# Self-attention's ring write moved from SyncE's queue to ScalarE's, in a relative-position attention layer

## Chip, cores and metric

The kernel runs on one NeuronCore of a Trainium2 chip. The metric is the device time of one launch in microseconds (us); the other cores of the chip take no part.

## What is computed

One decoder layer on x of shape (4, 1024, 256), with 16 heads of width 16, in three parts: self-attention with relative positions, cross-attention to 77 context tokens, and a mixture of eight experts. The change is in the first part, cut here to what matters:

```python
q, k, v = heads(w @ Wq.T), heads(w @ Wk.T), heads(w @ Wv.T)    # w = layernorm(x)
rp = heads(sin_rpe(Lq) @ Wr.T)                                 # 2*Lq - 1 relative positions
AC = einsum('bhid,bhjd->bhij', q + u_bias, k)
BD = rel_shift(einsum('bhid,hjd->bhij', q + v_bias, rp))       # row i is shifted by i columns
attn = softmax((AC + BD) * scale)
x = x + einsum('bhij,bhjd->bhid', attn, v)
```

The relative shift moves every row of BD by another number of columns, which is what the ring in DRAM is for.

## The kernel before, in words

`build_attention` works on 64 heads (4 batches of 16), each in 8 row tiles of 128 queries: 512 iterations of one pattern. All engines run the loop `steps`: `step(m, ...)` is for head m; in it the unshifted BD of head m is made, while the scores of head m-1 are finished, so that the two halves of the work are one head apart. The index `it` is the row tile.

The way of one row tile through the lines:

- PE, L516 (`unshifted`): matmuls of qv and rp into `pu`, 128x1152 in PSUM. `pu` has one buffer, so this waits until ScalarE has copied the tile before.
- ScalarE, L608: copies `pu` to the row buffer `ub`, which has two buffers (`it % 2`). At L607 it first waits until the ring write of two tiles earlier has landed, since that write reads the same half of `ub`.
- SyncE, L483 to L487: waits for the copy, then for the read of the same ring row by the head before, and issues the write of `ub[:, it % 2, :]` (576 KB) to `ring[it]` in DRAM.
- SyncE, L489 to L496: waits until row `r = (it + 3) % 8` of the ring has been written and until buffer `r % 4` of `bd` has been used up, and issues the read of that row with a skewed pattern (row pitch one element shorter), 512 KB into `bd`. This is the relative shift. The write of a row and its read are five iterations apart; the use of `bd` on VectorE comes three iterations after the read's issue.
- PE, L525 (`scores`): qu by kk into `pa`. VectorE, L632 (`total`): adds `pa` and `bd`, with a running minimum, into `sc`. ScalarE, L595 (`exponential`): exponential of `sc`.
- PE, L536: transposes of `sc`; VectorE, L623: copies of them to `pt`; PE, L552 and L558: the product with v and the combination; VectorE, L641 to L660: partial sums, and once a head the division and the addition to x.

ScalarE's order in an iteration is the exponential of tile it-1 of head m-1, then the copy of tile it of head m. SyncE's order is the write of tile it, then the read for tile it+3. PE's is transposes, unshifted, scores, combine, weighted.

GpSimd (POOL), L457 to L470, loads the operands qv, kk and qu of two heads at a time: 24 DMAs of 64 KB for 16 iterations, each into 16 partitions (`dst[g * DH:(g + 1) * DH, ...]`, L459), through a queue of its own.

Of the kernel before, what the change touches and what calls it, by code (L numbers as in the profile page):

```python
# [17 lines left out]
TPB = L // P  # L18
# [367 lines left out]
def build_attention(nc, t, d):  # L386

    ctx = ExitStack()
    with ctx:
        def sb(name, shape, dt):  # L390
            return ctx.enter_context(nc.sbuf_tensor(name, shape, dt))

        def sem(name):
            return t.ctx.enter_context(nc.semaphore(name))
# [5 lines left out]
        ub = sb("ub", [P, 2, UW], fp32)  # L400
# [18 lines left out]
        s_ub = sem("s_ub")  # L419
        s_wr = [sem(f"s_wr{i}") for i in range(TPB)]  # L420
        s_rd = [sem(f"s_rd{i}") for i in range(4)]
# [11 lines left out]
        s_fs = sem("s_fs")  # L433
        s_go = sem("s_go")
        s_sp = sem("s_sp")

        ring = d["ring"]

        def steps(eng, step):

            step(0, True, False, False)
            step(1, True, True, False)
            with eng.Fori(2, NH) as m:
                step(m, True, True, True)
            step(NH, False, True, True)

        with nc.Block() as block:
            @block.gpsimd  # L450
            def _(pool):
                nc.gpsimd.memset(qv[:, :, L:QW], 0.0).then_inc(s_pad, 1)
                nc.gpsimd.memset(vh[:, :, :], 0.0).then_inc(s_pad, 1)

                def load(dst, operand, two, side, s):

                    b, h = two // (H // 2), two % (H // 2)  # L457
                    for g, term in enumerate(TERMS):
                        pool.dma_start(dst[g * DH:(g + 1) * DH, bass.ds(two % 2 * 2, 2), 0:L],  # L459
                                       d["qsplit"][operand, term[side], bass.ds(h * 2 * DH, 2 * DH),  # L460
                                                   bass.ds(b * L, L)].rearrange("(a e) n -> e a n", e=DH)).then_inc(s, 16)
                load(qv, QV, 0, 0, s_qv)
                load(kk, KK, 0, 1, s_kq)
                load(qu, QU, 0, 0, s_kq)
                with pool.Fori(0, NH // 2 - 1) as two:
                    pool.wait_ge(s_u, two * 2 * TPB + 1)
                    load(qv, QV, two + 1, 0, s_qv)
                    pool.wait_ge(s_ac, two * 2 * TPB + 1)
                    load(kk, KK, two + 1, 1, s_kq)
                    load(qu, QU, two + 1, 0, s_kq)  # L470

            @block.sync
            def _(sp):
                sp.dma_start(sel[:, :], d["sel"]).then_inc(s_sel, 16)

                def step(m, ahead, main, tail):
                    for it in range(TPB):
                        r = (it + 3) % TPB
                        n = m - 1 if it + 3 < TPB else m
                        reads = it + 3 < TPB and main or it + 3 >= TPB and ahead  # L480
                        reused = reads and (it + 3 < TPB or main) and (type(n) is not int or n * TPB + r >= 4)
                        if ahead:
                            sp.wait_ge(s_ub, m * TPB + it + 1)  # L483
                            sp.sem_inc(s_sp, 1)
                            if main:
                                sp.wait_ge(s_rd[it % 4], (m * 2 - 1 + it // 4) * 16)
                            sp.dma_start(ring[it, :, :], ub[:, it % 2, :]).then_inc(s_wr[it], 16)  # L487
                        if reads:
                            sp.wait_ge(s_wr[r], (n + 1) * 16)  # L489
                            sp.sem_inc(s_sp, 1)  # L490
                            if reused:
                                sp.wait_ge(s_sc, n * TPB + r - 3)

                            skew = ring[r, :, :].rearrange("p w -> (p w)")[P - 1:P - 1 + P * (UW - 1)]
                            sp.dma_start(bd[:, r % 4, :],
                                         skew.rearrange("(p w) -> p w", p=P)[:, 0:L]).then_inc(s_rd[r % 4], 16)  # L496
                steps(sp, step)
# [93 lines left out]
            @block.scalar  # L591
            def _(act):
                def exponential(n, it):
                    act.wait_ge(s_sc, n * TPB + it + 1)
                    nc.scalar.activation(sc[:, it % 4, :], sc[:, it % 4, :], ACT.Exp, scale=-1.0,  # L595
                                         bias=mn[:, it % 4:it % 4 + 1]).then_inc(s_exp, 1)

                def step(m, ahead, main, tail):
                    for it in range(TPB):
                        if it >= 1 and main:  # L600
                            exponential(m - 1, it - 1)
                        if it == 0 and tail:
                            exponential(m - 2, TPB - 1)
                        if ahead:
                            act.wait_ge(s_u, m * TPB + it + 1)
                            if it >= 2 or main:
                                act.wait_ge(s_wr[(it - 2) % TPB], (m + (1 if it >= 2 else 0)) * 16)  # L607
                            nc.scalar.activation(ub[:, it % 2, :].rearrange("p (c n) -> p c n", c=3),  # L608
                                                 pu[:, :, 0:UB], ACT.Copy).then_inc(s_ub, 1)
                steps(act, step)  # L610
                exponential(NH - 1, TPB - 1)

# [1117 lines left out]
def build_program(nc, d):  # L1730
    t = Chip()
    t.ctx = ExitStack()
    with t.ctx:
        def sb(ctx, name, shape):
            return ctx.enter_context(nc.sbuf_tensor(name, shape, fp32))

        t.x = sb(t.ctx, "x_sb", [P, NT, D])
        t.ident = sb(t.ctx, "ident_sb", [P, P])
        t.s_ident = t.ctx.enter_context(nc.semaphore("s_ident"))
        t.s_rp = t.ctx.enter_context(nc.semaphore("s_rp"))  # L1740
        with ExitStack() as ctx:

            t.rp = ctx.enter_context(nc.sbuf_tensor("rp", [P, H, RW], bf16))
            t.vx = sb(ctx, "vx", [P, NT, H, VW])
            build_projections(nc, t, d)
            build_attention(nc, t, d)
        with ExitStack() as ctx:
            t.qT = sb(ctx, "qT_sb", [P, NT, KC, P])
            t.kbd = sb(ctx, "kbd", [P, KC, B, H // KC, S2])
            t.cv = sb(ctx, "cv", [S2, B, H, VW])  # L1750
            t.lncol = sb(ctx, "lncol_sb", [P, 4])
            build_cross_queries(nc, t, d)
            build_cross_attention(nc, t, d)
        build_experts(nc, t, d)
# [53 lines left out]
```

## Time and profile before

| | |
|---|---|
| median of 3 runs | 2970.45 us (2965.04 to 2970.76) |
| the profiled execution | 2957.52 us |
| its span, first to last instruction | 2955.8 us |
| busy share of the span | PE 83%, VectorE 71%, ScalarE 53%, POOL 18% |
| DMA, whole span | 670.46 MB, mean 227 GB/s |
| DMA queue q1 (SyncE's) | 188991 packets, 611.09 MB |
| DMA queue q0 (POOL's) | 26752 packets, 58.77 MB |

How to read it: a group of instructions shows busy time, the mean of one, and the idle time of its engine just before it with what ended that idle time. The DMA share is the mean busy share of the core's 16 DMA engines. For a DMA the issue is an instruction of its queue (SPq is SyncE's), and the landing is the time from the issue until all of its data has arrived. PEclk is TensorE's granted clock, in parts of full speed. Self-attention fills the span from about 230 to 1965 us; before it lie the projections, behind it cross-attention and the experts.

### The profile page before, as it was taken

What the parts mean: (1) busy time and instruction counts of PE and PEld (TensorE: products, weight loads), DVE (VectorE), ACT (ScalarE), POOL (GpSimd) and SP (SyncE); (2) the same over time, 40 slices, a digit from 0 to 9 for tenths busy, and PEclk for the clock granted to TensorE, in tenths of its full rate; (3) what the DMA queues carried; (4) which work ended last, traced back from release to release, by engine and by line L of the source; (5) the groups of instructions that cost most, each with busy time, mean ns of one, the idle gap of its engine ahead of it and who ended that gap; (6) DMA issues with size and microseconds to landing.
All of it is one profiled execution on the core that took longest, in us unless ns stands there. A gap on an engine that the chain in (4) does not pass through costs nothing. (4 is left out here: it accounts for less than half of the span.)

```text
span 2955.8 us, 69065 instructions
## 1 busy us (share of the span) xinstructions
PE 2440.0 (83%) x21712; PEld 1834.4 (62%) x21968; DVE 2101.5 (71%) x4069; ACT 1566.3 (53%) x1669; POOL 534.0 (18%) x873
## 2 busy tenths in 40 slices
PE   5557888888888888888888888876799579999999
PEld 3334666666666666666666666655577437777777
DVE  5565888888888888888888888888666744444444
ACT  3246666666666666666666666642566432222222
POOL 3352221222222112212212222101200210000000
PEclk8778999999999999999999999997899889999999
DMA  6969999999999999999999999960000200000000
GB/s 186 168 177 344 355 356 353 359 362 359 357 355 355 355 358 355 352 354 350 352 363 358 355 356 355 357 227 0 7 1 0 72 2 8 8 7 7 7 7 15
DMA packets 215789, 670.46 MB, mean 227 GB/s; under 512 B 31419, under 2 KB 70063, under 8 KB 215487
## 3 DMA queue, kind: packets, MB, share of 16 engines
q1 hardware_dynamic: 188991, 611.09, 56.9%
q0 software_dynamic: 26752, 58.77, 8.4%
q8 instruction: 28, 0.46, 0.1%
q14 instruction: 18, 0.15, 0.0%
HBM read 341.53 MB, written 328.20 MB: 227 GB/s over the span
## 5 line engine op out<-in xcount | busy, mean ns | idle before, releaser
L608 ACT ACTIVATE ub<-pu 128x1152 f32<-128x1152 f32 x512 | 579.2, 1131 | 504.2 <-DMA ring<-ub 453.5
L632 DVE CUSTOM_DVE_ANT_0 sc<-pa,bd 128x1024 f32<-128x1024 f32 x512 | 626.7, 1224 | 284.1 <-PE pa L525 253.9
L623 DVE COPY pt<-pp 128x512 f32<-128x512 f32 x1024 | 658.8, 683 | 27.3 <-PE pp L536 22.9
L595 ACT ACTIVATE sc<-sc,mn 128x1024 f32<-128x1024 f32 x512 | 586.3, 1145 | 124.7 <-DVE mn L632 120.6
L536 PE MATMUL pp<-ident_sb,sc 128*128 128x128 f32 x4096 | 578.3, 286 | 18.3 <-issue 17.8
L536 PEld LDWEIGHTS pp<-ident_sb,sc 128*128 128x128 f32 x4096 | 453.8, 144 | 127.9 <-issue 126.5
L516 PE MATMUL pu<-rp,qv 128*128 (+2 forms) x1920 | 360.1, 307 | 136.1 <-ACT ub L608 114.6
L552 PE MATMUL po<-pt,vh 128*32 128x128 f32 x8192 | 336.7, 283 | 153.2 <-DVE on L651 118.1
L516 PEld LDWEIGHTS pu<-rp,qv 128*128 (+1 forms) x1920 | 176.9, 101 | 234.5 <-issue 164.7
L552 PEld LDWEIGHTS po<-pt,vh 128*32 128x32 f32 x8192 | 197.5, 110 | 184.1 <-issue 122.4
L525 PE MATMUL pa<-kk,qu 128*128 (+1 forms) x768 | 255.7, 388 | 17.7 <-issue 4.8
L459 POOL DMA_DIRECT2D kk<-qsplit x256 | 129.7, 507 | 704.3 <-PE pa L525 675.3
L558 PEld LDWEIGHTS po<-sel,pb 128*128 128x128 f32 x1024 | 199.9, 195 | 73.5 <-issue 6.4
L459 POOL DMA_DIRECT2D qv<-qsplit x256 | 129.9, 508 | 552.3 <-issue 523.2
L1696 DVE TENSOR_TENSOR sg<-sg,zpU 128x512 f32<-128x512 f32 x96 | 66.0, 688 | 187.5 <-ACT sg L1667 187.5
L1667 ACT ACTIVATE sg<-pG 128x512 f32<-128x512 f32 x112 | 67.2, 600 | 238.8 <-PE zpB L1617 208.9
L558 PE MATMUL po<-sel,pb 128*128 128x17 f32 x1024 | 152.0, 224 | 0.5 <-DVE pb L641 0.4
L1653 ACT ACTIVATE hh<-hid 128x512 fp32r<-128x512 f32 x112 | 70.8, 632 | 149.3 <-DVE hid L1698 135.4
L641 DVE COPY pb<-po 128x128 f32<-128x128 f32 x512 | 146.5, 286 | 2.0 <-PE po L552 1.5
L1629 PE MATMUL zpO<-wd_high,hh 128*128 128x256 f32 x448 | 136.3, 304 | 0.1
L459 POOL DMA_DIRECT2D qu<-qsplit x256 | 129.7, 507 | 29.5
L1682 DVE TENSOR_TENSOR hl<-hid,hh 128x512 fp32r<-128x512 f32 x112 | 77.5, 692 | 75.7 <-ACT hh L1653 75.7
(185 smaller groups left out, 3372.2 us busy)
## 6 DMA issues: line engine op xcount, KB each, us to landing
ring<-ub SPq DMA_DIRECT2D x512, 576.0 KB, 5.2
bd<-ring SPq DMA_DIRECT2D x512, 512.0 KB, 6.2
qsplit<-parts SPq DMA_DIRECT2D x48, 384.0 KB, 5.0
qv<-qsplit POOLq DMA_DIRECT2D x256, 64.0 KB, 5.4
kk<-qsplit POOLq DMA_DIRECT2D x256, 64.0 KB, 5.8
qu<-qsplit POOLq DMA_DIRECT2D x256, 64.0 KB, 6.5
rp<-rsplit POOLq DMA_DIRECT2D x8, 1024.0 KB, 14.7
x_sb<-in_x SPq DMA_DIRECT2D x4, 1024.0 KB, 12.9
```

The source lines that it names most:

```text
L459: pool.dma_start(dst[g * DH:(g + 1) * DH, bass.ds(two % 2 * 2, 2), 0:L], d["qsplit"][operand, term[side], bass.ds(h * 2 * DH, 2 * DH), bas ...
L516: last = nc.tensor.matmul(pu[:, a // UB, a % UB:a % UB + b - a], qv[:, par, row:row + P], t.rp[:, h, col:col + b - a], start=True, stop=True)
L525: last = nc.tensor.matmul(pa[:, c * 512:(c + 1) * 512], qu[:, par, it * P:(it + 1) * P], kk[:, par, c * 512:(c + 1) * 512], start=True, st ...
L536: last = nc.tensor.transpose(pp[:, c, j * P:(j + 1) * P], sc[:, it % 4, (4 * c + j) * P:(4 * c + j + 1) * P], t.ident[:, :])
L552: last = nc.tensor.matmul(po[c:c + 32, 0:P], vh[:, j, :], pt[:, it % 2, j * P:(j + 1) * P], start=j < 4, stop=j >= 4)
L558: nc.tensor.matmul(po[:, P + it * VW:P + (it + 1) * VW], pb[:, it % 2, :], sel[:, :], start=True, stop=True).then_inc(s_comb, 1)
L595: nc.scalar.activation(sc[:, it % 4, :], sc[:, it % 4, :], ACT.Exp, scale=-1.0, bias=mn[:, it % 4:it % 4 + 1]).then_inc(s_exp, 1)
L608: nc.scalar.activation(ub[:, it % 2, :].rearrange("p (c n) -> p c n", c=3), pu[:, :, 0:UB], ACT.Copy).then_inc(s_ub, 1)
L623: nc.vector.tensor_copy(pt[:, it % 2, c * 512:(c + 1) * 512], pp[:, c, :]).then_inc(s_pt, 1)
L632: nc.vector.tensor_tensor_reduce(out=sc[:, it % 4, :], in0=pa[:, :], in1=bd[:, it % 4, :], scale=1.0, scalar=3e38, op0=ALU.add, op1=ALU.mi ...
L641: nc.vector.tensor_copy(pb[:, it % 2, :], po[:, 0:P]).then_inc(s_pb, 1)
L1629: last = nc.tensor.matmul(down_ps[:, i // 2, i % 2, :], (hidden_high, hidden_low)[a][0:m, par, i * P:(i + 1) * P], wd[b][0:m, c, :], start ...
```

## The change

SyncE's three steps for the write (wait for the copy, wait for the earlier read of the row, issue) go behind the copy in ScalarE's program. SyncE keeps the reads; its counter gets a name of its own.

```diff
         s_sp = sem("s_sp")
+        s_rs = sem("s_rs")
@@ SyncE
-                        if ahead:
-                            sp.wait_ge(s_ub, m * TPB + it + 1)
-                            sp.sem_inc(s_sp, 1)
-                            if main:
-                                sp.wait_ge(s_rd[it % 4], (m * 2 - 1 + it // 4) * 16)
-                            sp.dma_start(ring[it, :, :], ub[:, it % 2, :]).then_inc(s_wr[it], 16)
                         if reads:
                             sp.wait_ge(s_wr[r], (n + 1) * 16)
-                            sp.sem_inc(s_sp, 1)
+                            sp.sem_inc(s_rs, 1)
                             if reused:
                                 sp.wait_ge(s_sc, n * TPB + r - 3)
@@ ScalarE
                             nc.scalar.activation(ub[:, it % 2, :].rearrange("p (c n) -> p c n", c=3),
                                                  pu[:, :, 0:UB], ACT.Copy).then_inc(s_ub, 1)
+                            act.wait_ge(s_ub, m * TPB + it + 1)
+                            act.sem_inc(s_sp, 1)
+                            if main:
+                                act.wait_ge(s_rd[it % 4], (m * 2 - 1 + it // 4) * 16)
+                            act.dma_start(ring[it, :, :], ub[:, it % 2, :]).then_inc(s_wr[it], 16)
```

## Rows read from the trace of the kernel before

**Rows 1.** Busy time by stretch: us, engines with instructions, PEclk, DMA share, GB/s.

```profile
300.00:450.00 150.00, 125.25 (x1354) 95.44 (x1374) 122.37 (x248) 97.30 (x89) 33.56 (x67) 0.95 0.99 356
...
900.00:1050.00 150.00, 122.58 (x1371) 94.27 (x1394) 122.38 (x249) 97.66 (x88) 31.95 (x63) 0.98 1.00 355
...
1800.00:1950.00 150.00, 125.99 (x1410) 97.15 (x1430) 126.34 (x259) 100.64 (x91) 20.91 (x42) 0.98 0.99 356
```

**Rows 2.** Groups of ScalarE, 300 to 1950 us: busy, mean ns, idle before.

```profile
L595 ACT ACTIVATE sc<-sc,mn 128x1024 f32<-128x1024 f32 x486 | 556.5, 1145 | 109.6 <-DVE mn L632 105.9
L608 ACT ACTIVATE ub<-pu 128x1152 f32<-128x1152 f32 x486 | 549.7, 1131 | 462.0 <-DMA ring<-ub 428.6 <-PE pu L516 30.5
```

**Rows 3.** Waits, 300 to 1950 us: us in total, times, longest us.

```profile
ACT ub L608 <- DMA ring<-ub: 428.6, 379, 3.3
DVE sc L632 <- PE pa L525: 208.9, 290, 3.0
PE po L552 <- DVE on L651: 114.2, 61, 2.2
DVE sc L632 <- DMA bd<-ring: 14.7, 16, 1.8
```

**Rows 4.** Waits of SyncE's queue, 300 to 1950 us.

```profile
SPq L484 <- ACT ub L608: 1122.5, 486, 4.5
SPq L495 <- DVE mn L632: 5.2, 22, 0.3
```

**Rows 5.** DMA issues of the whole run: count, KB each, median us to landing.

```profile
ring<-ub SPq DMA_DIRECT2D x512, 576.0 KB, 5.2
bd<-ring SPq DMA_DIRECT2D x512, 512.0 KB, 6.2
...
qv<-qsplit POOLq DMA_DIRECT2D x256, 64.0 KB, 5.4
kk<-qsplit POOLq DMA_DIRECT2D x256, 64.0 KB, 5.8
qu<-qsplit POOLq DMA_DIRECT2D x256, 64.0 KB, 6.5
...
out_x<-x_sb SPq DMA_DIRECT2D x8, 512.0 KB, 2.9
```

**Rows 6.** Busy time by stretch, POOL's loads out or in flight; columns as in rows 1.

```profile
989.00:1006.00 17.00, 15.18 (x172) 11.65 (x179) 14.11 (x28) 12.29 (x13) 0.00 (x0) 1.00 1.00 378
1007.00:1022.00 15.00, 11.25 (x129) 8.57 (x129) 11.98 (x27) 7.83 (x8) 7.59 (x15) 1.00 0.97 326
1023.00:1031.00 8.00, 6.71 (x75) 5.22 (x80) 5.42 (x11) 6.13 (x6) 0.00 (x0) 1.00 1.00 363
1032.00:1043.00 11.00, 8.27 (x96) 6.38 (x97) 9.28 (x21) 6.70 (x7) 3.55 (x7) 1.00 1.01 346
1044.00:1058.00 14.00, 12.89 (x150) 9.63 (x151) 11.60 (x23) 10.62 (x10) 0.04 (x1) 1.00 1.01 386
1059.00:1075.00 16.00, 12.42 (x127) 9.63 (x128) 13.07 (x28) 9.26 (x9) 7.22 (x15) 0.89 1.02 339
```

**Rows 7.** Timeline of one iteration: start us, us, engine, line, operation.

```profile
999.93 1.13 ACT L608 ACTIVATE ub<-pu 128x1152 f32<-128x1152 f32 x1 [0.94 <-DMA ring<-ub]
...
1000.67 0.09 DVE L632 DVE_READ_ACCUMULATOR2_ANT mn<- 128x1 f32 x1
...
1000.96 1.14 ACT L595 ACTIVATE sc<-sc,mn 128x1024 f32<-128x1024 f32 x1
...
1001.16 0.32 SPq L487 DMA_DIRECT2D ring<-ub  x1
...
1001.67 0.32 SPq L495 DMA_DIRECT2D bd<-ring  x1
...
1006.99 4.33 POOL L459 DMA_DIRECT2D kk<-qsplit  x7 [0.16 <-issue]
```

## Prediction, made before the changed kernel was seen

> **What bounds it now.** I read the busy times by stretch first, to find what is full where the change acts. In self-attention the 16 DMA engines are busy for 0.99 to 1.00 of the time at 355 to 356 GB/s, at its start, middle and end alike, while PE and VectorE are busy for about 125 of 150 us and ScalarE for under 101 [rows 1]. The stretch from 300 to 1950 us holds 486 iterations [rows 2], so one takes 1650 / 486 = 3.40 us. Its bytes are 576 KB of write, 512 KB of read and 24 x 64 / 16 = 96 KB of POOL's loads [rows 5]: 1184 KB in 3.40 us is 357 GB/s, the rate of the rows. So the transfers alone account for the iteration.
>
> Next I read ScalarE's groups and the waits, to see how that fullness reaches the engines. ScalarE's largest wait is for the ring write of two tiles earlier, 428.6 us in 379 times [rows 2, 3]. VectorE waits 208.9 us for PE's scores, behind the same copy, but only 14.7 us for the data of the reads [rows 3]: writes are late, reads are in time. The DMA list says why: 512 KB to DRAM lands in 2.9 us behind the experts, where little else moves, but a 576 KB ring write takes 5.2 us and a read 6.2 us [rows 5]. They stand behind each other.
>
> Last I read SyncE's queue, which the change means to relieve. It waits 1122.5 us for the copy and 5.2 us for VectorE [rows 4]: it idles until the copy is done. In the timeline the copy ends at 999.93 + 1.13 = 1001.06 and the write is issued at 1001.16 [rows 7]. The hand-over costs 0.10 us; there is no late issue to win back.
>
> **The change, part by part** (512 times each; durations from the profiled execution, 2957.5 us, which is 0.4% below the median of 2970.45; the sum is a difference, added to the median).
>
> *The write's issue.* ScalarE now waits for the count that its own copy raises. Whether that is quicker than the 0.10 us to SyncE no row shows: between 0 and 0.2 us, I take 0.10. Gain nothing, and if 0.10 were won, a write would only join a full queue earlier.
>
> *ScalarE's time.* Now the exponential starts at 1000.96, 0.10 before the copy ends [rows 7]. After the change it stands behind the wait (0.10) and the issue, for which the nearest row is SyncE's 0.32 us. The upper end is POOL's issue, 4.33 us for seven or 0.62 each [rows 7]. So ScalarE loses 0.10 + 0.10 + 0.32 = 0.52 us an iteration (0.82 at the upper end). The cover is its idle time, (109.6 + 462.0) / 486 = 1.18 us [rows 2], most of it the wait for the write, which simply ends as before: 0.66 us stay. Behind the exponential wait PE's transposes and VectorE's copies of them; of the two engines PE has 25 of 150 us free [rows 1]. Cost 0 in the mean; what it costs if that cover is thin is the second rival. The counter's step and the register work for two waits go with this.
>
> *The wait for the read of the same row* moves to ScalarE too, ahead of the next exponential. That read was issued three iterations before, 10.2 us, and lands in 6.2 us [rows 5]; it stands open in neither place. Cost 0; above 10.2 us of landing it would hold ScalarE.
>
> *SyncE's reads.* They no longer stand behind the wait for the copy. A read needs VectorE's sum of four tiles earlier, here done by 1000.76, and was issued at 1001.67 [rows 7]: up to 0.9 us earlier. As the data is in time anyway (14.7 us of waits [rows 3]), this gives at most those 14.7 us, and only by taking DMA time from writes. I take 0.
>
> *The queues.* One queue held write, read, write, read in order of issue; now writes and reads lie in two queues beside POOL's. The bytes stay. With the engines full, a write that overtakes a read delays it by what it gains, and the other way round. The one number that could change is the rate at which full engines move bytes with two such queues at once. No row shows that. From both sides: stretches with POOL's loads in flight, the only second queue here, move 326, 346 and 339 GB/s, those without 378, 363 and 386, all at a DMA share near 1 [rows 6]; weighted by length 336.2 against 377.8. So a second queue can go with 11% less. The upper side is the best stretch, 386. POOL's loads also have more room to wait: they are issued an iteration or so into the pair of heads before the one that needs them.
>
> I take the rate as unchanged, since the loads that go with the drop are of another kind: 64 KB into 16 partitions (L459), which take 5.4 to 6.5 us, as long as nine times the bytes of a write [rows 5]. A slow load holds its engine, with or without a second queue. *SBUF — State Buffer* of the Trainium skill, section on the DMA port swizzle, says that DMA bandwidth depends on how many of SBUF's 16 ports the partitions reach, and by its table 16 neighbouring partitions reach four. By that rule the drop comes from the destination and the price of a second queue would be 0; by the rows alone it may be up to the 103 us below.
>
> **Sum:** 0 + 0 + 0 + 0: 2970 us.
>
> **Rivals.** *The two queues cost rate.* Reads and writes alternate on every engine, and full engines move what they move beside POOL's loads. For it: the drop in [rows 6]. Against it: the loads' own slowness. Self-attention's 512 iterations take 512 x 3.395 = 1738 us; stretches without loads are 39 of 81 us, so 837 us. At 336.2 instead of 377.8 they grow by 12.4%, 103 us: 3073. Half of that, 52 us, is 3022. It decides from the first per cent, as nothing hides a loss of rate.
>
> *ScalarE becomes the bound where no loads run.* There an iteration's 1088 KB at 378 GB/s take 2.95 us, and ScalarE's work grows from 2.28 to 2.80 us, or 3.10 with the dear issue. It has 12.29 busy of 17 us there [rows 6], 0.82 us idle an iteration; it decides above that, or somewhat below, as the exponential also waits for VectorE. At 3.10 against 2.95 the 837 / 2.95 = 284 iterations lose 0.15 us each, 43 us: 3013; with half of that 2991. Against it: 0.52 is well under 0.82.
>
> *Reads and writes side by side move faster.* Now both wait in one order, and a read that stalls at the head of the queue holds the write behind it, for which ScalarE waits 428.6 us [rows 3]. If stretches without loads rise from 377.8 to the 386 of the best, 837 us shrink by 2.1%, 18 us; if those with loads rise from 336.2 to 346, 901 us shrink by 2.8%, 26 us more: 2926 to 2952. *Perfetto Trace Analysis* of the Trainium skill, section DMA Optimizations, advises one DMA-issuing engine for inputs and another for outputs, above all in loops, which is this change; no run so far shows it. Against it: full engines at 1.00 leave no gap to fill [rows 1].
>
> *It does nothing of what it says:* the write still waits for the copy and the read of the row, so its issue stays at the copy's end plus 0.1. This is part of the forecast.
>
> **Chances.** Forecast, no change: 0.36. Two queues cost rate: 0.20. ScalarE the bound: 0.16. Faster side by side: 0.28. What a measurement of this kernel can tell from no change is about 0.2%, 6 us, so the forecast's own range is 2964 to 2977. Faster 0.28, same 0.36, slower 0.20 + 0.16 = 0.36. The range must hold most of both sides: down to just under 2926, so 2922, and up past 3022 and 3013 to 3035. Outside lie the outer part of the first rival and a rate above every row.
>
> **What would show it.** Right: in 300 to 1950 us the DMA share stays at 0.99 to 1.00 with 354 to 359 GB/s and about 486 iterations. A new queue holds 512 x 576 KB = 302 MB and q1 about 309 MB. The exponential starts 0.4 to 0.5 us after the copy's end; ScalarE's wait for the write falls from 428.6 to some 180 us, its idle time having shrunk by 486 x 0.52 = 253 us. Writes still land in about 5 us, reads somewhat later than 6.2. Wrong by rate: stretches without loads move far from 378 GB/s at a full DMA share, lower for the first rival, higher for the third. Wrong by ScalarE: the DMA share falls below 0.97 and the wait for the write vanishes, while ScalarE is near full. Wrong in the step on the reads: VectorE's 14.7 us of waits for them grow beyond 100.

## The result, and the profile after

The changed kernel takes 3092.89 us in the median of 4 runs (3080.37 to 3099.37), against 2970.59 us: a ratio of 1.0417, 95% interval 1.0398 to 1.0436. It is 122 us slower; no change had been forecast. The profiled execution has a span of 3094.9 us, 139 us above that of before, and nearly all of it lies in self-attention, which now ends 137 us later.

Busy time by stretch, columns as in [rows 1], to which these answer:

```profile
300.00:450.00 150.00, 120.73 (x1274) 92.32 (x1283) 114.66 (x230) 90.36 (x82) 32.29 (x64) 0.92 0.95 327
900.00:1050.00 150.00, 116.18 (x1255) 86.58 (x1273) 113.08 (x227) 91.29 (x81) 32.07 (x64) 0.98 0.97 331
1800.00:1950.00 150.00, 117.67 (x1282) 88.01 (x1301) 114.77 (x231) 91.86 (x83) 28.26 (x56) 0.98 0.96 330
```

The rate fell from 356 to 330 GB/s, the DMA share only from 0.99 to 0.96. Which waits grew, 300 to 1950 us (for [rows 2 to 4]; ScalarE's two groups, then waits of the engines and of SyncE's queue):

```profile
L590 ACT ACTIVATE sc<-sc,mn 128x1024 f32<-128x1024 f32 x449 | 515.8, 1149 | 277.6 <-ACT ub L603 176.6 <-DVE mn L632 101.0
L603 ACT ACTIVATE ub<-pu 128x1152 f32<-128x1152 f32 x450 | 507.1, 1127 | 362.0 <-DMA ring<-ub 354.5 <-PE pu L511 6.1
...
DVE sc L632 <- PE pa L520: 326.4, 332, 3.4
PE pu L511 <- ACT ub L603: 190.6, 213, 3.2
...
SPq L490 <- DVE mn L632: 1407.2, 449, 6.3
```

An iteration takes 1650 / 449.5 = 3.67 us, against 3.40. Two things are new on ScalarE: the exponential waits 176.6 us for the copy (it stands behind the copy's count and the issue), and yet the wait for the write is still there, 354.5 us. PE waits longer for the copies (95.2 us before) and VectorE longer for PE's scores (208.9 before). VectorE's wait for the reads' data, 14.7 us before, is gone. SyncE now waits only for VectorE: the reads go out the moment a buffer is free.

DMA queues (packets, MB, share) and issues (KB, median us to landing), for [rows 5]:

```profile
q1 hardware_dynamic: 115263, 309.06, 32.2%
q10 hardware_dynamic: 73728, 302.02, 24.6%
q0 software_dynamic: 26752, 58.77, 7.8%
...
ring<-ub ACTq DMA_DIRECT2D x512, 576.0 KB, 5.6
bd<-ring SPq DMA_DIRECT2D x512, 512.0 KB, 5.5
```

The write's landing went from 5.2 to 5.6 us, the read's from 6.2 to 5.5: they traded. The forecast had writes at about 5 us and reads somewhat above 6.2. Timeline of one iteration, for [rows 7]:

```profile
1004.66 1.23 DVE L632 CUSTOM_DVE_ANT_0 sc<-pa,bd 128x1024 f32<-128x1024 f32 x1 [0.33 <-PE pa L520]
1005.56 1.13 ACT L603 ACTIVATE ub<-pu 128x1152 f32<-128x1152 f32 x1 [0.92 <-DMA ring<-ub]
1005.92 0.32 SPq L490 DMA_DIRECT2D bd<-ring  x1
1006.80 0.33 ACTq L609 DMA_DIRECT2D ring<-ub  x1
...
1007.24 1.15 ACT L590 ACTIVATE sc<-sc,mn 128x1024 f32<-128x1024 f32 x1 [0.55 <-ACT ub L603]
```

The read goes out at VectorE's end, 1005.92, and the write 0.88 us after it; before, it was the write that went first, by 0.51 us. The copy ends at 1006.69, so the write's hand-over still takes 0.11 us, and the exponential starts 0.55 us after the copy.

The two row buffers tie these together: a copy waits for the write of two tiles earlier, so two iterations are one copy, its hand-over, the landing, and the time from the landing to the next copy into the same buffer. Means over all writes of the stretch, from the trace's issues and landings (us):

| kernel | copy | to the issue | landing of write | to the next copy | half the sum | landing of read |
|---|---|---|---|---|---|---|
| before | 1.13 | 0.12 | 5.43 | 0.13 | 3.40 | 6.69 |
| after | 1.13 | 0.13 | 5.87 | 0.22 | 3.68 | 5.86 |

The sum is an identity; what it shows is which term moved. Of the 0.28 us an iteration, 0.22 is the landing (0.44 over two iterations). In the kernel before 88% of the copies start within 0.15 us of the landing, so the landing is what releases them.

### The profile page after: what moved, and what is told of

Read it like the earlier page. It is cut to its first block and busy times, and to the rows that moved or that the text cites. A ratio compares the mean times of both kernels' runs of the same rounds, so it can differ in the third digit from the quotient of the medians.

```text
span 3094.9 us, 68569 instructions
## 1 busy us (share of the span) xinstructions
PE 2480.9 (80%) x21712; PEld 1844.9 (60%) x21968; DVE 2107.6 (68%) x4069; ACT 1578.2 (51%) x1669; POOL 532.1 (17%) x873
## 5 line engine op out<-in xcount | busy, mean ns | idle before, releaser
L531 PE MATMUL pp<-ident_sb,sc 128*128 128x128 f32 x4096 | 585.6, 288 | 17.8 <-issue 16.9
L511 PE MATMUL pu<-rp,qv 128*128 (+2 forms) x1920 | 367.7, 310 | 247.0 <-ACT ub L603 224.8
```

The source lines that it names most:

```text
L511: last = nc.tensor.matmul(pu[:, a // UB, a % UB:a % UB + b - a], qv[:, par, row:row + P], t.rp[:, h, col:col + b - a], start=True, stop=True)
L531: last = nc.tensor.transpose(pp[:, c, j * P:(j + 1) * P], sc[:, it % 4, (4 * c + j) * P:(4 * c + j + 1) * P], t.ident[:, :])
```

## The experiments

The first question was whether the second queue, the order of read and write, or ScalarE's held exponential costs the time.

**Both transfers on ScalarE's queue, write first.**

```diff
 act.dma_start(ring[it, :, :], ub[:, it % 2, :]).then_inc(s_wr[it], 16)
+if reads:
+    act.wait_ge(s_wr[r], (n + 1) * 16)
...
+    act.dma_start(bd[:, r % 4, :], ...).then_inc(s_rd[r % 4], 16)
```

> Both the writes and the reads are issued by ScalarE, write first, so there is one queue again, in the old order, while ScalarE carries even more (two issues of 0.33 us and the wait for its copy). Queue theory (two queues side by side cost rate): time back to about 2970 us, DMA share 0.99, 355 GB/s. Order theory (what costs is that reads now go out ahead of the write of the same iteration): also about 2970 us, as the write is first again. ScalarE theory (what costs is the exponential held behind the wait and the issue): 3093 us or more, up to 3200.

3027.36 us, ratio 1.0192 (1.0171 to 1.0212): between the two expectations, and at neither of them. ScalarE's waits, 300 to 1950 us:

```profile
ACT sc L574 <- issue: 462.1, 411, 1.5
ACT ub L587 <- DMA ring<-ub: 82.9, 86, 2.2
```

Writes land sooner than before, in 4.2 us (median; 4.90 in the mean), but a copy now starts 0.93 us after the landing it needs, against 0.13 before. ScalarE is late: 462.1 us of idle time before exponentials, in which nothing but its own issues shows, have taken the place of the wait for the write. The loss of this run is on ScalarE, so it does not tell the theories apart.

**The read held until the copy, two queues.**

```diff
 if reads:
     sp.wait_ge(s_wr[r], (n + 1) * 16)
     sp.sem_inc(s_rs, 1)
+    if ahead:
+        sp.wait_ge(s_ub, m * TPB + it + 1)
+        sp.sem_inc(s_rs, 1)
```

> As the changed kernel, two queues, but SyncE's read also waits for the copy of its iteration, so that it goes out beside the write and not ahead of it. Queue theory: stays at about 3093 us. ScalarE theory: stays at about 3093 us. Order theory: back to about 2970 us.

3052.29 us, ratio 1.0282 (1.0264 to 1.0301). Against the changed kernel 41 us are won back: so when the read is issued matters, but not alone. The write's landing is 5.78 us in the mean, and half of 1.13 + 0.13 + 5.78 + 0.12 is 3.58 us, the iteration. About half of what is won is the landing (5.87 to 5.78); the other half is the start of the next copy (0.22 to 0.12 us after the landing). With the read 0.05 us (median) behind the write, and no longer ahead of it, the write still does not land in the 5.43 us of one queue.

**ScalarE held by a small DMA of its own, both ring transfers on SyncE's queue.**

```diff
 ... ACT.Copy).then_inc(s_ub, 1)
+act.wait_ge(s_ub, m * TPB + it + 1)
+act.sem_inc(s_xs, 1)
+if it or main:
+    act.wait_ge(s_x, (m * TPB + it) * 16)
+act.dma_start(scrap[it, :, :], t.ident[0:16, :]).then_inc(s_x, 16)
```

> As the kernel before, both transfers on SyncE's queue, but ScalarE waits for its copy and issues a DMA of 8 KB to a spare tensor behind it, so that its exponential is held as in the changed kernel. ScalarE theory: about 3093 us, DMA share 0.96. Queue theory and order theory: within 10 us of 2970.

3278.75 us, ratio 1.1062 (1.1025 to 1.1098), but it tells nothing of the question: ScalarE waits here for the landing of its small DMA of the tile before, a wait that the changed kernel does not have:

```profile
ACT sc L600 <- DMA scrap<-ident_sb: 651.2, 338, 5.2
```

**Read ahead of the write in SyncE's program, one queue.** The two steps of SyncE change places, with the same waits.

> As the kernel before, both transfers on SyncE's queue, but in each iteration the read is issued before the wait for the copy and the write, so it goes out as early as in the changed kernel. Order theory: about 3093 us, the write landing later than 5.2 us. Queue theory and ScalarE theory: within 15 us of 2970.

2976.18 us, ratio 1.0029 (1.0015 to 1.0043). It did not do what it was for: SyncE still stands at the wait for the copy, so the read of a tile goes out 0.51 us behind the write of the tile before, and on the queue the order is write, read, as ever. It shows that a read issued one tile earlier costs little as long as that order stays: 9 us.

The second set separated the rate of bare transfers, the other pairing of queues, and ScalarE's hold without a DMA.

**Bare transfers behind self-attention.** The same writes and skewed reads, issued without compute:

```diff
+bare(sp, sp, 48, 5)            # writes' queue, reads' queue, count, lag
+bare(act, sp, 48, 5)
+bare(sp, None, 48, 5)
+bare(sp + act, None, 48, 5)
+bare(None, sp, 48, 5)
+bare(None, sp + act, 48, 5)
```

> The kernel before, with six stretches of bare transfers behind self-attention, with no compute: 48 pairs of ring write and skewed read, three pairs deep, first both on SyncE's queue and then the write on ScalarE's and the read on SyncE's; then 48 writes alone on one queue and on two, and 48 reads alone on one and on two. Queue theory: the second stretch moves 4 to 7% fewer GB/s than the first (some 370 against 350), with the DMA share near 1 in both; the stretches of one kind do not differ between one queue and two. If queues side by side cost nothing at all, the first two stretches agree within 1%, and the loss in the changed kernel comes from when transfers are issued.

The stretches, in that order (last two columns: DMA share, GB/s):

```profile
2000.00:2110.00 110.00, 0.00 (x0) 0.00 (x0) 0.00 (x0) 0.00 (x0) 0.00 (x0) 0.50 1.02 421
2130.00:2250.00 120.00, 0.00 (x0) 0.00 (x0) 0.00 (x0) 0.00 (x0) 0.00 (x0) 0.50 1.03 421
2260.00:2320.00 60.00, 0.00 (x0) 0.00 (x0) 0.00 (x0) 0.00 (x0) 0.00 (x0) 0.50 1.02 409
2330.00:2390.00 60.00, 0.00 (x0) 0.00 (x0) 0.00 (x0) 0.00 (x0) 0.00 (x0) 0.50 1.02 408
2400.00:2450.00 50.00, 0.00 (x0) 0.00 (x0) 0.00 (x0) 0.00 (x0) 0.00 (x0) 0.50 1.02 404
2470.00:2530.00 60.00, 0.00 (x0) 0.00 (x0) 0.00 (x0) 0.00 (x0) 0.00 (x0) 0.50 0.96 356
```

Pairs of write and read move 421 GB/s on one queue and on two, with 5.2 and 6.9 transfers in flight in the mean. So a second queue costs these transfers no rate at that depth, and 356 GB/s at a DMA share of 0.99 was not the engines' limit: at almost the same share they move 18% more, and 11% more than the 378 of the stretches without POOL's loads [rows 6]. The kernel's own in-flight count is (5.43 + 6.69) / 3.40 = 3.6, and 11.73 / 3.67 = 3.2 after; bare pairs were not run at that depth. (This is one execution, and its time of 3510.51 us includes these stretches.)

**The queues exchanged: SyncE writes, ScalarE reads ahead of its copy.**

```diff
 SyncE:   wait for the copy, issue the write
-         wait for the buffer, issue the read
 ScalarE: exponential
+         wait for the buffer, issue the read
          copy
```

> Two queues the other way round: SyncE issues the writes, ScalarE the reads, ahead of its copy, so that the exponential behind the copy is not held by a wait for the copy. Queue theory alone: as the changed kernel, 3060 to 3093 us. If the held exponential is a part of the loss, it falls between 2990 and 3060. If neither, 2970.

3108.39 us, ratio 1.0469 (1.0414 to 1.0524). The exponential is not held by the write's issue here (it starts 0.25 us after the copy in the mean, 0.62 in the changed kernel), and the time is no better; the write again lands in 5.86 us in the mean. The read's wait and issue now stand ahead of the copy, which starts 0.31 us after the landing.

**ScalarE held by an extra activation, one queue.** Behind the copy stand a wait for its own count and a copy of 240 columns, later of 400.

```diff
 ... ACT.Copy).then_inc(s_ub, 1)
+act.wait_ge(s_ub, m * TPB + it + 1)
+nc.scalar.activation(hold[:, 1, :], hold[:, 0, :], ACT.Copy).then_inc(s_xs, 1)
```

> The kernel before, one queue on SyncE, but ScalarE waits for its own copy and then runs an extra activation of 240 columns (some 0.4 us), so that the exponential starts about 0.5 us after the copy's end, as in the changed kernel, without a DMA of ScalarE's. ScalarE theory: 3020 us or more, and the DMA share falls to 0.97 or less. Queue theory: within 10 us of 2970, the wait for the write taking up the hold.

> As the run with ScalarE held on one queue, with an extra activation of 400 columns, so that the exponential starts about 0.6 us behind the copy's end in the mean, as in the changed kernel (0.44 in the run with 240). If the hold has no share in the loss: within 15 us of 2970. If it has: 2990 or more.

2970.78 us, ratio 0.9995 (0.9984 to 1.0007), and 2967.20 us, ratio 0.9993 (0.9984 to 1.0003). In the second the exponential starts 0.53 us after the copy's end in the mean (0.62 in the changed kernel). ScalarE's wait for the write pays for it, 428.6 us before [rows 3]:

```profile
ACT ub L613 <- DMA ring<-ub: 266.8, 244, 3.0
```

On one queue a hold nearly as long as that of the changed kernel costs nothing. In the changed kernel 57 copies that started over 0.15 us after the landing stood behind an exponential held this way, 21.7 us in all between 300 and 1950 us; halved by the two buffers, that is some 11 us of the loss at most.

**All transfers in SyncE's queue, POOL's loads too.**

```diff
-pool: load(qv ...), load(kk ...), load(qu ...)   # 24 DMAs for two heads
+sp:   after each read, one load of qv, or one of kk and one of qu
```

> The kernel before, with the loads of qv, kk and qu moved from POOL's queue into SyncE's, one or two of them in each iteration, so that self-attention has one queue in all. If queues side by side cost rate, and that is why POOL's loads go with a drop from 378 to 336 GB/s, the drop goes away: 2900 to 2945 us. If the drop comes from the loads themselves (64 KB into 16 partitions), the time stays within 15 us of 2970.

2956.87 us, ratio 0.9949 (0.9927 to 0.9970): 15 us faster, just inside the second expectation and far from the first. Writes land in 5.09 us in the mean, but copies start 0.43 us after the landing, 0.13 before, which takes most of that back. The edit changes two things, the queue of the loads and their timing, since they now go out one or two in an iteration and no longer in a row.

By now the landing of the write through two buffers was the theory, and rate the rival. Four row buffers tell them apart; their room comes from `sc`, which can do with two.

```diff
-ub = sb("ub", [P, 2, UW], fp32)
+ub = sb("ub", [P, 4, UW], fp32)
-sc = sb("sc", [P, 4, L], fp32)
+sc = sb("sc", [P, 2, L], fp32)
...
-if it >= 2 or main:
-    act.wait_ge(s_wr[(it - 2) % TPB], (m + (1 if it >= 2 else 0)) * 16)
+if it >= 4 or main:
+    act.wait_ge(s_wr[(it - 4) % TPB], (m + (1 if it >= 4 else 0)) * 16)
...
```

> A control for the next two: the kernel before with two buffers of sc in place of four (VectorE's sum of tile it then waits for the transposes of tile it-2, which stand ahead of its scores on PE anyway). All theories: within 10 us of 2970.

> The kernel before with four row buffers ub in place of two (room from sc, as in the control), so that a copy waits for the write of four tiles earlier. Rate theory (the DMA engines are full, two queues cost rate): within 15 us of 2970, the landing of a write grows to 8 us or more. Landing theory (the bare transfers reach 421 GB/s, so the engines are not full; the time is copy plus landing of a write, shared by two row buffers): 2820 to 2920 us, ScalarE's wait for the write all but gone, over 370 GB/s.

> The changed kernel (two queues) with four row buffers. Rate theory: stays at about 3090 us. Landing theory: falls to within 30 us of the same kernel with one queue, 2820 to 2950 us, as the landing no longer matters.

The control: 2971.07 us, ratio 1.0005 (0.9994 to 1.0016). One queue, four buffers: 2860.94 us, ratio 0.9641 (0.9619 to 0.9664). Two queues, four buffers: 2825.39 us, ratio 0.9528 (0.9500 to 0.9555). The same move of the write that costs 4.2% with two buffers gains 2861 to 2825, 1.2%, with four; the two are 36 us apart, where at most 30 had been expected. Busy time by stretch, ScalarE's waits and VectorE's for the reads, 300 to 1650 us, of one queue:

```profile
300.00:1650.00 1350.00, 1156.67 (x13195) 905.27 (x13403) 1180.77 (x2370) 926.90 (x844) 318.81 (x630) 0.98 1.02 379
...
ACT sc L595 <- DVE mn L632: 325.7, 422, 2.2
...
ACT ub L608 <- PE pu L516: 94.0, 63, 3.1
...
DVE sc L632 <- DMA bd<-ring: 26.8, 29, 1.7
```

and of two:

```profile
300.00:1650.00 1350.00, 1184.70 (x13472) 931.34 (x13687) 1206.22 (x2422) 943.00 (x862) 323.41 (x642) 0.98 1.02 387
...
ACT sc L590 <- DVE mn L632: 309.7, 431, 1.2
...
ACT ub L603 <- PE pu L511: 98.0, 57, 2.8
...
DVE sc L632 <- DMA bd<-ring: 0.3, 1, 0.3
```

No copy waits for a write any more in either, though with two queues a write takes 7.95 us to land. The rate is 379 and 387 GB/s. VectorE is now the busiest engine with 1206 of 1350 us, and PE is close behind with 1185; which of them sets the pace was not tried. With two queues VectorE's wait for the reads' data is gone (26.8 us to 0.3), which goes with the gain of the second queue here. The rate theory, which expected some 2970 and 3090 us, is dead, and this version beats both kernels.

**The read held until PE's next product, two queues.**

```diff
+    if ahead:
+        sp.wait_ge(s_u if it + 1 < TPB else s_ub, ...)     # unshifted of tile it + 1
+        sp.sem_inc(s_rs, 1)
```

> The changed kernel, two queues, with each read held until PE has made the next tile's unshifted product, some 0.8 us or more after the write's issue, so that the write has the engines first. Rate theory: stays at 3050 to 3093 us. Landing theory: writes land in 5.3 us or less and the time falls below 3020, towards 2970.

3093.35 us, ratio 1.0406 (1.0361 to 1.0451): the landing theory expected under 3020 and missed. The write's landing fell only to 5.62 us, with the read 0.9 us (median) behind it, and not to 5.3; in one queue, 0.51 us ahead of the read, a write landed in 5.43. And a copy starts 0.47 us after the landing, 0.22 in the changed kernel, which takes back the 0.25 us that the landing won: the sum over two iterations is the same. The read now waits for PE; copies waited 88.8 us for PE's products between 300 and 1650 us, 6.1 in the changed kernel between 300 and 1950:

```profile
ACT ub L606 <- DMA ring<-ub: 189.3, 175, 3.7
...
ACT ub L606 <- PE pu L514: 88.8, 38, 3.1
```

That the gain was eaten by this tie to PE is a reading of these rows and was not tried by itself.

The last question: does the write land later because it lost its place ahead of the read, or because of the second queue?

**One queue, the read ahead of the write.** SyncE's step now makes the read of tile it+4 first and then the write of tile it.

```diff
-r = (it + 3) % TPB
+r = (it + 4) % TPB
...
+if reads: ... issue the read
 if ahead: ... issue the write
-if reads: ... issue the read
```

> The kernel before, one queue on SyncE, ScalarE untouched, but each read is made one tile earlier and issued ahead of the write, so that the write stands behind a read in the queue, where before it stood ahead of it. If what costs in the changed kernel is that the write no longer has the engines ahead of the read, this costs too without a second queue: writes land in 5.8 us or more in the mean (5.43 before), reads sooner than 6.69, and the time is 3040 to 3130 us. If it is the second queue itself that costs, 2970.

3171.03 us, ratio 1.0685 (1.0665 to 1.0706), above the 3040 to 3130 expected. Writes land in 5.99 us in the mean, reads in 5.50. There is no second queue and ScalarE is untouched: the order alone makes writes land late. Part of the loss is another matter, as SyncE, waiting to issue the read, leaves a finished copy waiting; here the copy ended at 1001.39:

```profile
1000.26 1.13 ACT L608 ACTIVATE ub<-pu 128x1152 f32<-128x1152 f32 x1
...
1001.73 0.32 SPq L489 DMA_DIRECT2D bd<-ring  x1
...
1002.24 0.34 SPq L496 DMA_DIRECT2D ring<-ub  x1
```

The mean from the copy's end to the write is 0.38 us, 0.12 before. Of the growth of two iterations, 7.57 - 6.80 = 0.77 us, the landing is 0.56 and this hand-over 0.26; the next copy starts 0.05 sooner.

The run also bears on the rate at the kernel's own depth. The landings of a write and a read add up to 12.12 us before, 11.73 in the changed kernel and 11.49 here, so 3.6, 3.2 and 3.0 transfers are in flight. This run, with one queue, moves 320 GB/s; the changed kernel, with two, 330:

```profile
300.00:1950.00 1650.00, 1298.03 (x13844) 964.41 (x13844) 1220.29 (x2448) 960.26 (x872) 331.19 (x656) 0.95 0.95 320
```

At nearly the same number in flight two queues move no less than one.

**Four buffers, two queues, and POOL's loads on SyncE.**

> A version meant to be faster: the changed kernel with four row buffers, and POOL's loads moved to SyncE's queue. With VectorE busy for 89% where it bounds, there is little left to win: 2790 to 2825 us if POOL's loads held up the transfers there as well, 2825 within 10 us if VectorE alone sets the pace.

2837.86 us, ratio 0.9548 (0.9532 to 0.9564): 12 us above the version with POOL's own queue, just outside the second expectation. Where landings no longer matter, moving the loads gains nothing. The fastest is the changed kernel with four row buffers.

## Why the prediction was wrong

**What bounds the kernel.** This step failed: "So the transfers alone account for the iteration." A DMA share of 0.99 was read as full engines at their limit. Bare transfers move 421 GB/s at a share of 1.02 and the kernel itself 387 with four buffers. What bounded it was the loop of copy, landing and copy through two row buffers. The rows were there: 428.6 us of waits for writes, 14.7 for reads [rows 3]. The text says that "writes are late, reads are in time", and then treats a microsecond of either as worth the same.

**The queues.** From full engines it followed that "a write that overtakes a read delays it by what it gains, and the other way round", so that the term was 0. It is the term that was missed: reads had slack and writes had none. In one queue the write went first by 0.51 us and landed in 5.43 us, the read paid with 6.69. In two queues they land in 5.87 and 5.86. *DMA: Bandwidth & Descriptors* of the Trainium skill, section on queues, rings and completion order, says that each DMA engine takes turns between the queues that have work for it; equal landings are what that would give, and the trace agrees, though no run shows the turns themselves. The 0.44 us, halved by the two buffers, are 0.22 of the 0.28 us an iteration. The rest is a later start of the copy after the landing, 0.22 for 0.13 us. Of the copies over 0.15 us late, 53 stood behind an exponential that had waited for VectorE, 46.9 us in all (43 and 23.4 us before); with the read held until the copy only one did, though the exponential started as late behind the copy (0.62 us). That points to VectorE, which waits longer for PE's scores, more than to ScalarE's hold; it was not tried by itself.

**SyncE's reads.** "Up to 0.9 us earlier" is what happened: 0.88 us ahead of the write in the timeline. The step gave this 0, adding that it helps "only by taking DMA time from writes". It did take it: holding the read until the copy won 41 us back, about half of it from the write's landing.

**The hand-over and ScalarE's time.** The hand-over held (0.10 us foretold, 0.11 measured). The exponential was to start 0.4 to 0.5 us after the copy's end; it started 0.55 us after it in the timeline and 0.62 in the mean, and a hold of 0.53 us on one queue cost nothing. But the wait for the write did not fall to some 180 us, it stood at 354.5. The idle time before an exponential did grow, by 0.39 us (109.6 / 486 to 277.6 / 449), but the iteration grew by 0.27 us with the landings, which gave most of that cover back. The wait for the read of the same row stayed without a cost: the write's issue followed the copy after 0.13 us in the mean.

**The rivals.** The first, "two queues cost rate", had 103 us for 122 measured, and its sign, lower rates without loads: stretches of the changed kernel without POOL's loads move 345, 341 and 334 GB/s, 378, 363 and 386 before [rows 6] (some loads still land in the first us of these stretches; from 996 on the first moves 340):

```profile
990.00:1011.00 21.00, 16.18 (x185) 12.23 (x189) 16.88 (x34) 12.75 (x12) 0.00 (x0) 1.00 0.98 345
...
1027.00:1041.00 14.00, 11.97 (x131) 8.67 (x132) 10.62 (x20) 9.50 (x9) 0.00 (x0) 1.00 1.00 341
...
1053.00:1073.00 20.00, 18.79 (x200) 14.86 (x202) 16.95 (x32) 14.24 (x13) 0.00 (x0) 0.91 0.91 334
```

Its mechanism is still wrong: two queues move bare pairs as fast as one and the four-buffer kernel faster. The size came near by chance, and the sign that was named, a lower rate at a full share, could not tell a slower engine from fewer transfers in flight. The second, ScalarE as the bound, had 43 us at most. Of its sign the DMA share came, 0.95 to 0.97, but not the rest: the wait for the write did not vanish, and ScalarE was busy for only 90 to 92 of 150 us. The third had the time falling to between 2926 and 2952 us. It came with the advice of *Perfetto Trace Analysis* of the Trainium skill, section DMA Optimizations, to give inputs and outputs different issuing engines: with two row buffers the measurement goes against it by 4.2%, with four it agrees by 1.2%.

**POOL's loads.** The drop beside them was put on their 16 partitions, with the rule of *SBUF — State Buffer* of the Trainium skill, section on the DMA port swizzle. With the loads in SyncE's queue 15 us went, 0.5%. That is too little to tell ports from queues, and the cause of the drop stays open.

## What to carry to other kernels

A high DMA busy share does not say that the engines are at their limit (here 0.99 went with 356 GB/s and 1.02 with 421); look for the buffer whose release ends the waits, add up its loop (fill, issue, landing, release), and compare the rate with that of the same transfers alone. In one queue the order of issue was a priority here (5.43 us for the write ahead, 5.99 behind): before splitting it, ask which transfer has slack and which has none, because in two queues both landed alike. Where landing time bounds through a pair of buffers, try two more buffers first; here the second queue paid only then.

## What was not expected of the hardware

In the one execution with bare transfers, skewed reads alone move 404 GB/s on one queue and 356 on two, at four in flight, while writes do not care (409 and 408) and neither do pairs (421 and 421). Why was not tried; in the kernels all reads of the ring stand in one queue. And a DMA of 8 KB on a queue of its own, beside the ring's traffic, takes 3.7 us to land, more than the 2.9 us of 512 KB where little else moves [rows 5].
